# The last gate's transpose ahead of a pair's maximum, the last expert matrix in two transfers, and unread and wider products ahead of the tail

## The edit

On VectorE the transpose of expert 15 is issued before the maximum and subtraction of pair 6, and not behind them. The last matrix (number 47) comes in two transfers of 512 KB, and its product waits for the second half ahead of its fifth group of rows. Three unread products stand between `down(14)` and `down(15)`. The products of the late keys and values (n = 4) have their 8 columns repeated 16 times, 128 columns in all, of which the first 8 are read; those of the early ones (first = 0, n = 12) are unchanged, with one copy. `times` is taken as `P // (n * B) if first else 1`.

```diff
-def load_half(sp, sem, pages, m, half, experts):
+def load_half(sp, sem, pages, m, half, done, experts):
...
-        .then_inc(arrived(sem, m), 16)
+        .then_inc(done, 16)
...
             released(max(x for x in range(m) if page_of(x) == page_of(m)))
-            load_matrix(sp, sem, pages, m, experts)
+            if m < 3 * E - 1:
+                load_matrix(sp, sem, pages, m, experts)
+            else:
+                load_half(sp, sem, pages, m, 0, arrived(sem, m), experts)
+                load_half(sp, sem, pages, m, 1, sem.last_half, experts)
...
-        sp.wait_ge(arrived(sem, 3 * E - 1), 16 * use_of(3 * E - 1))
+        sp.wait_ge(arrived(sem, 3 * E - 1), landings(3 * E - 1))
+        sp.wait_ge(sem.last_half, 16)
...
             dve.wait_ge(done, 2 if first else 1)
+            step = P if first else n * B
             for c in range(C):
-                last = v.tensor_scalar(dst[:, c, first * B:(first + n) * B], ps[:, at, c * n * B:(c + 1) * n * B],
+                last = v.tensor_scalar(dst[:, c, first * B:(first + n) * B], ps[:, at, c * step:c * step + n * B],
                                        bias[:, c:c + 1], scale, ALU.add, ALU.mult)
...
             gate(e)
+            turned(e)
             if e == E - 1:
                 below_maximum(6)
-            turned(e)
...
             for n in range(FK):
+                if e == E - 1 and n == FK // 2:
+                    pe.wait_ge(sem.last_half, 16)
                 j = n % 4
...
+            times = P // (n * B) if first else 1
             for f in range(C):
+                out = ps[:, at, f * n * B * times:(f + 1) * n * B * times].rearrange("p (r n) -> p r n", r=times)
                 for c in range(C):
-                    last = mm(ps[:, at, f * n * B:(f + 1) * n * B], w[c][:, f * P:(f + 1) * P],
-                              t.o2T[:, c, first * B:(first + n) * B], start=(c == 0), stop=(c == C - 1),
-                              skip_group_check=True)
+                    last = mm(out, w[c][:, f * P:(f + 1) * P],
+                              t.o2T[:, c, first * B:(first + n) * B].unsqueeze(1).to_broadcast([P, times, n * B]),
+                              start=(c == 0), stop=(c == C - 1), skip_group_check=True)
...
         scored((7,))
         down(E - 2)
+        busy(3)
         down(E - 1)
         busy(2)
```

More of the change, by code:

```diff
@@ L72 @@
 page11 page12 page13 page14 page15 page16 page17 page18 page19 page20 page21 page22 x1_moved u_up stats_step
-oc_squared oc_mean x1_added wo_step pB_dve pB_pool ut_act ut_dve o_kept
+oc_squared oc_mean x1_added wo_step pB_dve pB_pool ut_act ut_dve o_kept last_half
 """
@@ L310, in _ @@
         sp.wait_ge(sem.u_half, 1)
-        load_half(sp, sem, pages, 20, 0, experts)
+        load_half(sp, sem, pages, 20, 0, sem.page20, experts)
         sp.wait_ge(sem.u_done, 1)
-        load_half(sp, sem, pages, 20, 1, experts)
+        load_half(sp, sem, pages, 20, 1, sem.page20, experts)
         sp.wait_ge(sem.ptr_done, 2 * B)
@@ L318, in _ @@
         sp.wait_ge(sem.u_half, B)
-        load_half(sp, sem, pages, 21, 0, experts)
-        load_half(sp, sem, pages, 22, 0, experts)
+        load_half(sp, sem, pages, 21, 0, sem.page21, experts)
+        load_half(sp, sem, pages, 22, 0, sem.page22, experts)
         sp.wait_ge(sem.u_done, B)
-        load_half(sp, sem, pages, 21, 1, experts)
-        load_half(sp, sem, pages, 22, 1, experts)
+        load_half(sp, sem, pages, 21, 1, sem.page21, experts)
+        load_half(sp, sem, pages, 22, 1, sem.page22, experts)
         sp.wait_ge(sem.ao_done, 1)
```

## The program it belongs to

```python
x = x + layernorm(scan(layernorm(x)))            # a gated linear recurrence
n = layernorm(x)
o = slot_query + mha(slot_query, n, n)           # 16 slots, 16 heads
for e in range(16):                              # one expert for each slot
    h = layernorm(o[e]) * g[e] + b[e]
    y[e] = (silu(h @ W1[e] + b1[e]) * silu(h @ Wg[e] + bg[e])) @ W2[e] + b2[e]
o = o + y
x = x + layernorm(mha(n, o, o))                  # every token attends to the 16 slots
```

## Where the time went without the edit

| | |
|---|---|
| time, median of 2 runs | 243.05 us (239.19 and 246.91) |
| profiled execution | 240.54 us, span 238.9 us on the slowest core (core 3) |
| spans of the 8 cores | 232.7 to 238.9 us |
| TensorE / VectorE / ScalarE busy | 85% / 57% / 31% of the span |
| chain that ended last | TensorE 52%, VectorE 25%, issue 10%, ScalarE 5% |
| granted clock of core 3, 188 to 191 us | 1.00 |
| 191 to 192 us | 0.62 |
| 192 to 204 us | 0.50 |
| 204 to 205 us | 0.56 |
| from 205 us | 1.00 |

### One profiled run, no edit

The page is one execution under the profiler, slowest core; times in us unless marked ns, Lnnn a source line. Parts: engine busy times, 40 slices in busy tenths (PEclk is TensorE's granted clock), DMA queues, the critical chain, the costliest instruction groups (busy, mean ns, idle before and its releaser), DMA issues.

```text
span 238.9 us, 4525 instructions; the slowest of 8 cores (232.7 to 238.9 us)
## 1 busy us (share of the span) xinstructions
PE 202.4 (85%) x1520; PEld 138.3 (58%) x1520; DVE 135.6 (57%) x341; ACT 73.6 (31%) x169; POOL 44.4 (19%) x84
## 2 busy tenths in 40 slices
PE   6389999995877999888899899889989699886890
PEld 6374655552444578755566456476677488455680
DVE  0457677898897753032555454412577836488742
ACT  0022435866553452121222111101011630435461
POOL 2108353232430000000001000020000002054732
PEclk9857999998899999997999999967999955899997
DMA  6999999999995897897999999999999480001153
GB/s 126 296 357 314 340 335 332 339 337 333 333 358 220 316 246 197 246 287 232 340 311 320 343 343 344 335 335 343 332 343 337 156 343 0 0 4 44 44 132 132
DMA packets 10997, 62.26 MB, mean 261 GB/s; under 512 B 1232, under 2 KB 1376, under 8 KB 4832
## 3 DMA queue, kind: packets, MB, share of 16 engines
q1 hardware_dynamic: 10976, 61.99, 79.1%
HBM read 57.79 MB, written 4.19 MB: 259 GB/s over the span
## 4 chain that ended last, share of the span: by engine, by line
PE 52%; DVE 25%; issue 10%; ACT 5%; DMA 3%; POOL 2%; DVEq 1%; POOLq 0%; ACTq 0%
PE ps L737 8%; PE ps L1420 7%; PE ps L782 6%; PE ps L760 5%; PE ps L1435 5%; PE ps L1632 4%; PE ps L1374 3%; DVE sg L1159 3%; PE ps L1452 3%; PE ps L721 3%; ACT sg L1021 3%; DMA xt<-x 3%; DVE x_st L512 2%; DVE sg L1164 2%; DVE mxA L1207 2%
## 5 line engine op out<-in xcount | busy, mean ns | idle before, releaser
L1420 PE MATMUL ps<-expert_page,hT 128*32 128x256 f32 x512 | 34.7, 411 | 1.3 <-DVE hT L1150 1.3
L1021 ACT ACTIVATE sg<-sg 128x512 f32<-128x512 f32 x16 | 10.1, 630 | 68.9 <-DVE sg L1159 68.9
L737 PE MATMUL ps<-nT,w 128*128 128x512 f32 x64 | 30.9, 636 | 0.0
L1420 PEld LDWEIGHTS ps<-expert_page,hT 128*32 128x32 f32 x512 | 19.7, 118 | 11.8 <-issue 5.0
L1435 PE MATMUL ps<-expert_page,hgT 128*32 128x256 f32 x256 | 18.1, 386 | 6.8 <-DVE hgT L1171 6.3
L737 PEld LDWEIGHTS ps<-nT,w 128*128 128x128 f32 x64 | 12.7, 206 | 14.6 <-issue 14.6
L1159 DVE TENSOR_TENSOR sg<-ps,bias 128x512 f32<-128x512 f32 x16 | 11.0, 690 | 13.7 <-PE ps L1420 13.3
L1632 PE MATMUL ps<-nv,pT 128*128 128x256 f32 x64 | 15.0, 382 | 2.6 <-ACT pT L1070 2.6
L760 PE MATMUL ps<-n2T,mk 128*128 128x512 f32 x32 | 16.0, 653 | 1.1 <-DVE n2T L595 1.1
L1435 PEld LDWEIGHTS ps<-expert_page,hgT 128*32 128x32 f32 x256 | 8.1, 109 | 14.9 <-issue 12.5
L721 PE MATMUL ps<-ident,n 128*128 128x128 f32 x64 | 9.3, 293 | 7.4 <-DVE n L531 4.2
(11 more groups left out here) (173 smaller groups left out, 327.2 us busy)
## 6 DMA issues: line engine op xcount, KB each, us to landing
expert_page<-experts SPq DMA_DIRECT2D x45, 1024.0 KB, 19.2
expert_page<-experts SPq DMA_DIRECT2D x6, 512.0 KB, 6.1
xt<-x SPq DMA_DIRECT2D x4, 512.0 KB, 11.3
x_kept<-xt SPq DMA_DIRECT2D x4, 512.0 KB, 13.8
xt<-x_kept SPq DMA_DIRECT2D x2, 1024.0 KB, 7.4
out<-xt SPq DMA_DIRECT2D x8, 256.0 KB, 2.4
w<-mix_w SPq DMA_DIRECT2D x1, 1044.0 KB, 9.9
head_w<-head_w SPq DMA_DIRECT2D x1, 512.0 KB, 31.9
```

Source lines behind the costliest of these rows:

```text
L737: last = mm(ps[:, PROJ[u][e] + k, :], w[:, c, e * P:(e + 1) * P], t.nT[:, u % 2, c], start=(c == 0), stop=(c == C - 1))
L1021: a.activation(t.sg[:, :], t.sg[:, :], ACT.Silu).then_inc(sem.ug_silu, 1)
L1420: last = mm(ps[ROWS * j:ROWS * (j + 1), UG + q, n * D:(n + 1) * D], t.hT[:, c], w[:, c, j * D:(j + 1) * D], start=(c == 0), stop=(c == C - ...
```

## Expected

TensorE's queue was taken as the path around the change. From 239 to 240.5 us, a slowest-core gain of 2 to 4 us, mostly from the clock beside 0.5 to 0.7 us won directly, gave 236.8 us, range 233.5 to 240.3 us.

## Measured

Faster: a run takes 1.4% less time than it did.

The ratio of the changed kernel to the kernel before is 0.986, with a 95% interval of 0.979 to 0.993; the lowest times are 236.41, 236.99, 237.19 and 237.20 us against 239.19, 239.72 and 240.22 us. The medians over all executions are 248.53 us of 11 (236.41 to 257.35) and 245.32 us of 10 (239.19 to 251.38). The profiled execution took 236.05 us, before 240.54 us.

What follows compares the result with a forecast made beforehand.

Steps and rivals of the forecast that it cites:

- the base of the sum: Time of the kernel before from which the forecast gain was taken: 239 to 240.5 us.
- the idle gap of 2 us ahead of the last products: Slowest core, TensorE idle from 188.48 to 190.48 us, waiting for expert 15's transpose; the low clock follows behind it.
- a core with a shorter fall (core 7): Core 7, whose clock fell for a much shorter stretch: its span is 5.6 us shorter, cited for the clock's price.
- The price of the clock: Slowest core behind the gap: chain on TensorE for about 10 us at half clock; full clock would save 5 us.
- The transpose: Expert 15's transpose on VectorE, issued first, starts at about 188.65 us; its result comes 1.1 us earlier.
- The direct gain: Ahead of expert 15's products: early transpose less what the unread products give back, 0.5 to 0.7 us won.
- The unread products: Three products filling TensorE's gap before expert 15: 1.3 to 1.6 us at full clock, giving back most of the early transpose.
- How often the clock would still fall: Clock holds on most cores, falls some microseconds on one or two; slowest core gains 2 to 4 us, not 5.
- Two transfers: Last matrix in two transfers: brings nothing on the slowest core, as the matrix has landed by then.
- Wide products cost little: Wide products behind the last results cost little, as eight-column ones already take as long as their weight loads.

## Afterwards

### Why the prediction was wrong in its time, and in what it was right

- **The time, and the step that failed.** Forecast were 236.8 us, between 233.5 and 240.3. The median over the 11 executions was 248.53 us and lies outside. The step that failed is the base of the sum, "from 239 to 240.5 us": one of the two times known of the kernel before was 246.91 us, and what made it longer stood in the sum at nothing. The runs showed that term to be 10 to 20 us: in 7 of 11 executions some cores of a die had a mean granted clock of 0.80 to 0.85 and the time was 246.84 to 257.35 us. Seven of ten executions of the kernel before took over 242 us, up to 251.38, so it is not the change that brings it; why some cores are held is open. The other four executions and the profiled one, called undisturbed here, took 236.05 to 237.20 us, around the forecast.
- **The main cause.** Apart from that, the kernel became 1.4% faster (ratio 0.986, 0.979 to 0.993), because TensorE's clock no longer falls from 2.4 to 1.2 GHz between the last experts and the tail. Before, it fell there on all eight cores of the profiled execution; after, on none. On the slowest core the stretch from expert 14's last products to the first maximum of the late scores went from 17.45 to 12.10 us. In the old order at the full clock it takes 12.57 us (measured on a core of the old kernel with only the three unread products added, whose clock held), so about 4.9 us of the 5.35 are the clock and 0.5 us the order. The Trainium skill, "TensorE: Matmul & The Clock Gate", section "What's actually happening", states the same two levels; the windows here show 0.50 and 1.00.
- **Two falls, not one.** The prediction saw one cause, the idle gap of 2 us ahead of the last products, and took a core with a shorter fall (core 7) as the same thing in small. There are two, and core 7 fell at 196 us, 7 us behind its gap of 1.61 us: the other one. With only the products of the late keys and values widened, seven of eight cores still fell, behind gaps of 2.0 to 2.1 us. With everything changed but these products, still 8 columns wide, the gap fall was gone and four of eight cores fell some microseconds later, behind the narrow products. Where the gap was closed, 8 of 14 cores fell behind narrow products and 0 of 24 behind wide ones. Closing the gap takes away the costlier fall: with the products narrow, the longest such stretch was 14.7 us, and two executions took 236.44 and 235.89 us, no more than the full change. The section "HAM oscillation — how this bites in real kernels" of the same page of the Trainium skill names waits in which TensorE idles as what brings its low clock back. The waits of its example are 3 to 5 us; the first fall agrees in kind, though here 2.0 us of idle time were enough; the second came behind TensorE busy for 1.99 and then 1.67 of 2.00 us, where the profile has no such gap.
- **The price of the clock, right in size by luck.** Forecast were 5 us, as half of about 10 us in which the chain that ended last lay on TensorE at the low clock. That chain lies on TensorE for 12.8 of the 13.0 us from 191.73 to 204.76 us, and half of it would be 6.4 us. It came to 4.9 us: from the unread products behind expert 15 to the first maximum of the late scores TensorE was busy for 7.4 us and not 12.9, and at the full clock it stood still for 0.32 us for VectorE and for 0.40 and 0.34 us for ScalarE, where it had waited for 0.21 us in all.
- **The transpose, right in size.** It was forecast 1.1 us earlier, and came 1.17 us earlier (1.20 instead of 2.37 us after the start of expert 14's products). What the forecast did not see is that it now waits for those very products, which read the buffer that it writes; a late matrix of expert 14 therefore delays it. On four of the eight cores before (2, 4, 5 and 6) the transpose was also not what the last products waited for last, but the last matrix; on core 6, whose gap was 2.46 us, it came 1.5 us after the transpose's result. There the early transpose alone can't close the gap.
- **The direct gain, right in size.** Forecast were 0.5 to 0.7 us, with the unread products giving back most of the 1.1. The last products started 2.49 us after those of expert 14 instead of 3.07, 0.58 us less.
- **The unread products, not needed beside the early transpose.** The forecast let them fill the gap so that the clock would hold. Either is enough: with the unread products alone in the old order the gap shrank to 0.5 us and no core fell in it, and without them the early transpose left an idle time of 0.87 us, no core of eight fell, and the stretch took 11.8 us instead of 12.1 on most cores. Beside the transpose they are a cost of 0.3 us: 0.55 us in the start of the last products, less 0.24 us by which the results come later behind them, as ScalarE is then still at the exponentials of another pair. On a core where the last matrix comes 2 us late they might still be needed; no run shows it.
- **How often the clock would still fall, wrong.** Forecast was a fall of some microseconds on one or two cores; it was none of eight, in the full change and in two variants of it (without the unread products, and with the last matrix in one transfer).
- **Where the rest of the 5.35 us went.** The span of the slowest core fell by 4.5 us (238.9 to 234.4). It started the stretch 0.30 us later, waiting for a matrix, and its tail took 34.59 us instead of 34.04, with the clock at 0.79 between 212 and 220 us: part of the clock was lost again later. A core that kept its clock often lost it later: with the products narrow, the four cores that held fell for 3.4 us in the tail and the four others did not. Over the executions the gain is 3.4 us (1.4% of 240), as the profiled one was the slowest of the four undisturbed ones of the kernel before in this comparison (239.19 to 240.54 us).
- **Two transfers, right.** They were forecast to bring nothing on the slowest core. With one transfer the ratio to the kernel before is 0.985 (0.979 to 0.991). On three other cores of the profiled execution the second half came in last, and two transfers saved about 0.4 us there by an estimate from the starts.
- **Wide products cost little, right.** At the full clock eight of them took 1.05 us with 128 columns and 1.04 us with 8, and from `o2T` to the late maximum it is 7.01 instead of 6.90 us.

Left open: why some cores hold the clock behind the narrow products and others do not; in one execution of the kernel with everything changed but the narrow products TensorE was busy for 1.67 of 2.00 us ahead of a fall on one core and for 1.68 and 1.56 of 2.00 us on another, which kept 1.00. The early transpose with wide products and nothing else, and a timed comparison that resolves the 0.3 us of the unread products, were not tried. The kernels with narrow products, with wide products alone and without unread products have one or two undisturbed times each, so their part in the kernel's time is read from the clock and the stretch of their cores.

### What to carry to other kernels

Where a serial chain of small products follows a busy stage, read the granted clock on every core and not only on the slowest one: here half of the clock cost up to 4.9 us on a stretch of 12.6. Then look what ends the gap on each core: it was a VectorE instruction on four cores here and a transfer on the other four. Take the gap away at its root, here by moving one VectorE instruction that TensorE waits for ahead of two that it doesn't; unread work that fills a gap which is already closed only delays what stands behind it. A product whose time is set by its weight load can be made wide at little cost (0.1 us over 16 of them here); with the gap closed, that kept the clock on 24 of 24 cores up to the tail, though the time of the slowest core did not show it.

### What the runs showed of the hardware

- The clock fell with no gap to be seen: on core 0 of the kernel with narrow products TensorE was busy for 1.99 and 1.67 of 2.00 us and was then granted 0.50 for 6.8 us. TensorE's busy row does not tell the two cases apart.
- What a core lost differs much from one to the next in one execution: before, the time at 0.50 between the experts and the tail was 3.4 us on cores 2, 5 and 7 and 13.6 us on core 3, and the spans follow it (232.7 to 233.3 against 238.9 us).
- Moving 128 columns instead of 8 through a loaded 128x128 float32 weight made no difference to the time of eight such instructions (1.05 and 1.04 us).
- How long TensorE had been idle went with the first fall: of the kernel before and the one with wide products alone, all ten cores with 2.00 to 2.46 us of idle time ahead of the last products were granted 0.50 behind it, and none of the six with 1.34 to 1.88 us.
- A core that held its clock between the experts and the tail often lost it in the tail: with the narrow products 4 of 4 that held and 0 of 4 that fell, without the unread products 5 of 8, each for 3.4 us. In the full change two cores fell so, and their tails took 34.59 us instead of 33.9 to 34.2.
